# First block's attention: query and key produced turned for four token tiles at once, with the rotary halves swapped by transfers

## What was changed

Query and key are now made turned: the weights' 128 columns are the stationary operand and four tiles (512 tokens) the moving one, so that one product gives 128 rows of query or key for four windows. Eight such products serve four windows; the first eight stand ahead of the first window and two more are made in each of the first twelve steps. ScalarE takes a product out of PSUM with its bias, four transfers of 32 partitions each bring the swapped halves into a second tile, and the rotary step is a product with the cosine, one with the sine (on VectorE, every second one on GpSimd) and a sum. The eight transposes of query and key in each window are gone. Values are still made per window. The value product with the probabilities stands behind the next window's scores, and its result goes to other PSUM banks than the scores. Only the first two of the eight opening products are done in fp32. Four tiles are normalised before the first product, where it was one. GpSimd makes most rests of the split weights. The jobs on the modulation vectors are seven, where they were eight, and go through two buffers. The small tiles kept for the whole program are placed in another order and the base of the second block's operands is rounded to 512 bytes plus a fixed residue. The cut diff:

```diff
--- before.py
+++ after.py
...
-        self.ident = mem.sb("ident", [P, P])
         self.half = mem.sb("half", [P, 1])
         self.eps = mem.sb("eps", [P, 1])
+        self.scale, self.bvs = mem.sb("scale", [P, 32]), mem.sb("bvs", [P, C])
+        self.m16 = mem.sb("m16", [P, 16])
+        self.ident = mem.sb("ident", [P, P])
...
+        rows_odd = m.chunk("rows_odd")
+        group_rows = [w2_first, rows_odd]
+        heads_odd = m.sb("heads_odd", [P, 2, C, D])
+        heads = [(w1_first.raw_hi, w1_first.raw), (heads_odd[:, 0], heads_odd[:, 1])]
+        ev = m.sb("ev", [P, 2, D])
+        sw = m.sb("sw", [P, 2, D])
         v = m.sb("v", [P, 2, D])
...
+        def qks(w):
+            return [QK + 2 * w, QK + 2 * w + 1] if 0 <= w < N - K else []
+        SEQ = [("qk", n) for n in range(QK)] + [("v", 0)]
+        for w in range(N + 1):
+            SEQ += [("v", w + 1)] * (w + 1 < N) + [("qk", n) for n in qks(w)] + [("out", w - 1)] * (w > 0)
...
+            def swap(n):
+                p = n % 2
+                sp.wait_ge(ev_done, n + 1)
+                wait(sp, rope_done[p], n // 2)
+                for q in range(4):
+                    to, of = slice(32 * q, 32 * q + 32), slice(32 * (q ^ 1), 32 * (q ^ 1) + 32)
+                    sp.dma_start(sw[to, p], ev[of, p]).then_inc(swap_loaded[p], 16)
...
+            def rest(n, hi, columns):
+                c = weights.chunks[n]
+                pool.wait_ge(weights.hi_done, hi)
+                pool.tensor_tensor(c.lo[:, :, columns], c.raw[:, :, columns], c.hi[:, :, columns].bitcast(F32),
+                                   ALU.subtract).then_inc(weights.lo_done, 1)
+            def turned_by_sin(n):
+                p = n % 2
+                if n < 2:
+                    pool.wait_ge(const_loaded, 48)
+                pool.wait_ge(swap_loaded[p], 64 * (n // 2 + 1))
...
+            rest(1, 3, slice(0, D))
+            for t in range(K, 2 * K):
+                spread(t)
+            turned_by_sin(0)
+            rest(2, 4, slice(0, D))
+            turned_by_sin(2)
+            turned_by_sin(4)
+            turned_by_sin(6)
+            made_product(pool, "qk", 1)
+            rest(0, 2, slice(0, D // 2))
...
+            def evacuate(n):
+                part = n % QK
+                p = n % 2
+                made_product(act, "qk", n)
+                if n == 0:
+                    act.wait_ge(turned_done, 2)
+                if n > 1:
+                    act.wait_ge(cos_done, n - 1)
+                    act.wait_ge(swap_loaded[p], 64 * (n // 2))
+                at = COL["b_q0" if part < C else "b_k0"] + part % C
+                act.activation(ev[:, p], bank("qk", n), ACT.Identity, bias=cols[:, at:at + 1],
+                               scale=DH ** -0.5 if part < C else 1.0).then_inc(ev_done, 1)
...
+                if w > 0:
+                    act.wait_ge(pv_mm, w)
+                    if w > 1:
+                        made_product(act, "out", w - 2)
+                    act.activation(oh[:], ps_t[:, 0, :].rearrange("p (c t) -> p c t", c=C), ACT.Copy).then_inc(oh_done, 1)
+                if w == N:
+                    return
+                if w in (N - K + 1, N - K + 2):
+                    next_weights.round_hi(act, w - (N - K + 1))
...
+                for n in qks(w):
+                    evacuate(n)
+                for i in range(2):
+                    act.wait_ge(prt_mm, 2 * w + 1 + i)
+                    if i == 0:
+                        wait(act, pv_mm, w)
+                    act.activation(prt[:, 4 * i:4 * i + 4], ps_t[:, i, :].rearrange("p (h t) -> p h t", h=4),
+                                   ACT.Copy).then_inc(prt_out, 1)
...
+            def by_cos(n):
+                if n == 0:
+                    dve.wait_ge(const_loaded, 48)
+                dve.wait_ge(ev_done, n + 1)
+                if n >= 2 * QK and n % QK == 0:
+                    dve.wait_ge(score_mm, K * (n // QK - 1))
+                dve.tensor_tensor(*with_table(head_tile(n), ev[:, n % 2], cos), ALU.mult).then_inc(cos_done, 1)
+            def by_sin(n):
+                p = n % 2
+                dve.wait_ge(swap_loaded[p], 64 * (n // 2 + 1))
+                dve.tensor_tensor(*with_table(sw[:, p], sw[:, p], sin), ALU.mult).then_inc(sin_done[p], 1)
+            def rope(n):
+                p = n % 2
+                dve.wait_ge(cos_done, n + 1)
+                dve.wait_ge(sin_done[p], n // 2 + 1)
+                dve.tensor_tensor(head_tile(n), head_tile(n), sw[:, p], ALU.add).then_inc(rope_done[p], 1)
+            def value_out(w):
+                made_product(dve, "v", w)
+                wait(dve, pv_mm, w - 1)
+                dve.tensor_tensor(v[:, w % 2], bank("v", w), bv[:], ALU.add).then_inc(v_done, 1)
...
+            for c in range(C):
+                split_first(c)
+            right = slice(D // 2, D)
+            dve.wait_ge(weights.hi_done, 1)
+            dve.tensor_tensor(wqkv[0].lo[:, :, right], wqkv[0].raw[:, :, right], wqkv[0].hi[:, :, right].bitcast(F32),
+                              ALU.subtract).then_inc(right_lo, 1)
+            by_cos(0)
+            by_cos(1)
+            by_sin(1)
+            rope(1)
+            by_cos(2)
+            normalise(4)
+            rope(0)
...
+            def step(w):
+                dve.wait_ge(score_mm, w + 1)
+                dve.tensor_reduce(negmax[:], ps_s[:].rearrange("p a (h k) -> p (a h) k", k=P), AX.X, ALU.max,
+                                  negate=True).then_inc(max_done, 1)
+                if w > 0:
+                    rest_of_output(w - 1)
+                if w > 1:
+                    finish_window(w - 2)
+                if w in PREP_AT:
+                    normalise(PREP_AT[w])
+                if w + 1 < N:
+                    value_out(w + 1)
+                for i in range(2):
+                    heads_ = slice(4 * i, 4 * i + 4)
+                    dve.wait_ge(exp_done, 2 * w + i + 1)
+                    dve.reciprocal(rsum[:, heads_], sums[:, heads_]).then_inc(rsum_done, 1)
+                    dve.wait_ge(rsum_done, 2 * w + i + 1)
+                    dve.tensor_tensor(pr[:, heads_], pr[:, heads_], rsum[:, heads_].unsqueeze(2).to_broadcast([P, 4, P]),
+                                      ALU.mult).then_inc(pr_done, 1)
+                    if w in WEIGH_AT and i == 0:
+                        weigh(WEIGH_AT[w], (0, 1))
+                for n in qks(w)[:1]:
+                    by_cos(n)
+                if w in WEIGH_AT:
+                    weigh(WEIGH_AT[w], (2, 3))
+                if w in (N - K + 1, N - K + 2):
+                    next_weights.rest_lo(dve, w - (N - K + 1))
+                for n in qks(w)[1:]:
+                    by_cos(n)
+                    by_sin(n)
+                    rope(n)
+                for n in qks(w)[:1]:
+                    rope(n)
+                if w in PREP_AT:
+                    split_rows(PREP_AT[w])
+                if w in WEIGH_AT:
+                    finish_job(WEIGH_AT[w])
+                if w == 10:
+                    finish_job(len(PARTS))
+            for w in range(N):
+                step(w)
...
+            def two_in_fp32():
+                pe.wait_ge(weights.loaded[0], 16)
                 for c in range(C):
...
...
+                    pe.wait_ge(affine_done, c + 1)
+                    for n in range(2):
+                        mm = pe.matmul(bank("qk", n), wqkv[0].raw[:, c, n * P:(n + 1) * P], hf_first[:, c, :], start=c == 0, stop=c == C - 1)
+                        if c == C - 1:
+                            mm.then_inc(prod_mm, 1)
...
+            def head_product(n):
+                b, part = divmod(n, QK)
+                h, l = group_rows[b % 2].parts
+                w = wqkv[part // C]
+                at = slice(part % C * P, (part % C + 1) * P)
+                if n == 2:
+                    pe.wait_ge(right_lo, 1)
+                if n in (C, QK):
+                    pe.wait_ge(weights.lo_done, 1 if n == C else 3)
+                if part == 0:
+                    pe.wait_ge(hl_done, K * (b + 1))
+                free_bank("qk", n)
                 for c in range(C):
-                    if n == 0:
-                        pe.wait_ge(first_chunk, c + 1) if c < C - 1 else pe.wait_ge(affine_done, 1)
-                    mm = pe.matmul(ps_mm[:, n % 2, :], hf_first[:, c, :], wqkv[n].raw[:, c, :], start=c == 0, stop=c == C - 1)
-                mm.then_inc(qkv_mm, 1)
+                    if n == 2:
+                        pe.wait_ge(hl_done, c + 1)
+                    mm = triple(pe, bank("qk", n), [x_[:, c, at] for x_ in w.parts], (h[:, c, :], l[:, c, :]), c == 0, c == C - 1)
+                mm.then_inc(prod_mm, 1)
...
-                if live(w2, N):
-                    wait(pe, rope_done, w2 + 1)
-                    wait(pe, prt_out, 2 * w2)
-                    for i in range(2):
-                        for c in range(C):
```

(212 more changed lines are left out.)

598 lines of the change are left out of this document (219 added, 379 removed).

## What the kernel has to compute

```python
x = _rmsnorm(group_x, scale1)
x = x * (1 + sc_msa) + sh_msa              # sc, sh, g: silu(context) @ W_ada + b_ada, split in six
xw = x.reshape(B * nw, WIN, D)             # WIN = 128
qkv = xw @ W_qkv + b_qkv
q, k, v = jnp.split(qkv, 3, axis=-1)
q = _rope(q.reshape(B * nw, WIN, H, DH))   # x * cos + concat([-x2, x1]) * sin, halves of 32
k = _rope(k.reshape(B * nw, WIN, H, DH))
v = v.reshape(B * nw, WIN, H, DH)
scores = jnp.einsum('bqhd,bkhd->bhqk', q, k) / jnp.sqrt(jnp.float32(DH))
attn = jax.nn.softmax(scores, axis=-1)
o = jnp.einsum('bhqk,bkhd->bqhd', attn, v).reshape(B, L, D)
o = o @ W_out + b_out
x = res + g_msa * o
```

## The kernel as it stood

| | |
|---|---|
| Time, median of 2 runs | 1021.33 us (1020.12 to 1022.54) |
| The profiled execution | 1029.17 us |
| Span of its slowest core (6) | 1027.3 us |
| Spans of the other cores | 1012.1 to 1025.7 us |
| Mean granted clock, cores 0 to 5 / 6 and 7 | 0.992 to 0.997 / 0.967 |
| Busy PE / DVE / ACT / POOL (core 6) | 97% / 63% / 41% / 28% |
| Chain that ended last: PE / DVE / DMA | 88% / 4% / 3% |

### Profiler output for the unedited kernel

The page is one execution under the profiler, slowest core; times in us unless marked ns, Lnnn a source line. Parts: engine busy times, 40 slices in busy tenths (PEclk is TensorE's granted clock), DMA queues, the critical chain, the costliest instruction groups (busy, mean ns, idle before and its releaser), DMA issues.

```text
span 1027.3 us, 13337 instructions; the slowest of 8 cores (1012.1 to 1027.3 us)
## 1 busy us (share of the span) xinstructions
PE 995.9 (97%) x5011; PEld 730.8 (71%) x5011; DVE 642.7 (63%) x943; ACT 424.6 (41%) x1004; POOL 283.7 (28%) x213
## 2 busy tenths in 40 slices
PE   6799999999999999999999999999999999999997
PEld 3588787787787888888888888887878644444343
DVE  2887876778774563324424335546979866666795
ACT  3354434365654431221222113234442466666674
POOL 0011001021201130202202110232240299998602
PEclk9888888999999999999999999999999999999998
DMA  8904121321222900210120042089877505210201
GB/s 251 270 27 126 31 62 32 113 66 52 71 85 71 267 14 7 77 37 10 52 62 11 11 142 74 1 159 194 155 143 161 121 1 100 56 41 1 53 1 41
DMA packets 44106, 83.44 MB, mean 81 GB/s; under 512 B 4330, under 2 KB 4798, under 8 KB 43843
## 3 DMA queue, kind: packets, MB, share of 16 engines
q1 hardware_dynamic: 41924, 78.48, 29.3%
q10 hardware_dynamic: 2118, 4.11, 2.0%
HBM read 58.84 MB, written 15.80 MB: 73 GB/s over the span
## 4 chain that ended last, share of the span: by engine, by line
PE 88%; DVE 4%; DMA 3%; ACT 2%; SPq 1%; issue 1%; POOL 0%; DVEq 0%; ACTq 0%
PE psum L72 20%; PE psum L74 19%; PE psum L73 19%; PE psum L1715 7%; PE psum L1156 6%; PE psum L1736 6%; PE psum L1720 2%; DMA qkv_xw<-x 2%; PE psum L732 2%; PE psum L771 2%; PE psum L713 2%; DMA win_wqkv_raw<-in_w_qkv 2%; PE psum L750 1%; PE psum L697 1%; ACT win_pr L428 1%
## 5 line engine op out<-in xcount | busy, mean ns | idle before, releaser
L1175 DVE TENSOR_REDUCE all_mx<-psum 128x1 f32<-128x512 f32 x256 | 161.6, 683 | 50.8 <-PE psum L1156 50.2
L1649 ACT ACTIVATE l_prob<-psum 128x512 f32<-128x512 f32 x256 | 130.9, 613 | 59.3 <-PE psum L1715 58.9
L982 DVE CAST ff_gh<-ff_g 128x512 fp32r<-128x512 f32 x64 | 34.8, 544 | 176.5 <-ACT ff_g L946 173.9
L946 ACT ACTIVATE ff_g<-psum,l_cols 128x512 f32<-128x512 f32 x64 | 44.1, 690 | 241.8 <-PE psum L74 241.8
L1628 POOL TENSOR_TENSOR l_acc<-l_acc,l_prob 128x2048 f32<-128x2048 f32 x27 | 126.4, 4681 | 7.6 <-ACT l_prob L1649 4.2
L72 PE MATMUL psum<-l_rows_hi,l_w_lo 128*128 128x512 f32 x208 | 82.6, 397 | 0.0
L74 PE MATMUL psum<-l_rows_hi,l_w_hi 128*128 128x512 f32 x208 | 81.3, 391 | 0.0
L73 PE MATMUL psum<-l_rows_lo,l_w_hi 128*128 128x512 f32 x208 | 81.3, 391 | 0.0
L72 PE MATMUL psum<-win_wqkv_hi,win_hl 128*128 128x512 f32 x180 | 78.0, 434 | 0.8 <-issue 0.8
L1156 PE MATMUL psum<-all_kst,all_qst 96*128 96x512 f32 x192 | 74.7, 408 | 1.9 <-DVE all_mx L1175 1.1
L72 PE MATMUL psum<-ff_w_hi,ff_gl 128*128 128x512 f32 x192 | 75.7, 394 | 0.0
(11 more groups left out here) (241 smaller groups left out, 2149.3 us busy)
## 6 DMA issues: line engine op xcount, KB each, us to landing
ff_w_raw<-in_w_ff SPq DMA_DIRECT2D x5, 1024.0 KB, 18.4
win_xw<-in_x SPq DMA_DIRECT2D x16, 256.0 KB, 3.7
win_xres<-in_x SPq DMA_DIRECT2D x16, 256.0 KB, 2.9
x<-win_xo SPq DMA_DIRECT2D x16, 256.0 KB, 2.2
ff_xw<-x SPq DMA_DIRECT2D x16, 256.0 KB, 2.7
ff_xres<-x SPq DMA_DIRECT2D x16, 256.0 KB, 5.4
x<-ff_xo SPq DMA_DIRECT2D x16, 256.0 KB, 2.1
qkv_xw<-x SPq DMA_DIRECT2D x16, 256.0 KB, 6.4
```

Source lines behind the costliest of these rows:

```text
L946: act.activation(g[:, c_ % 2], ps_f[c_ % 2], ACT.Gelu_apprx_tanh, bias=cols[:, COL["b_ff1"] + c_:COL["b_ff1"] + c_ + 1]).then_inc(gelu_don ...
L982: dve.tensor_copy(gh[:, p], g[:, p]).then_inc(gh_done, 1)
L1175: dve.tensor_reduce(self.mx[:, p, col:col + 1], self.bank(at), AX.X, ALU.max).then_inc(self.done, 1)
L1649: act.activation(prob[:, kt % RING, h], ps_st[:, count(item, U, HG * kt + h) % BANKS, :], ACT.Exp).then_inc(exp_done, 1)
```

## Measured

New time over old: 1.0335, so slower.

The changed kernel takes 1056.33 us (median of 11 runs) against 1021.17 us for the kernel before in runs beside it: 1.0335 times, 95% interval 1.0299 to 1.0371. It is slower by 35 us. In some executions the cores of one die show a lower granted clock and the time is longer (1121.5 and 1127.0 us here); ratios leave these out. The profiled execution took 1053.78 us; its slowest core (4) spans 1051.9 us.

A forecast was written before the change was run, and what follows sets the result against it. The prediction took TensorE to bound the window stage. Transposes 16, jobs 2, opening 4 and lining up operands 4, less 4 for waits, gave 22 us, to about 999; it said 998 for lower-clock cores, between 978 and 1018.

The forecast's parts named there:

- TensorE sets the pace: Window stage: TensorE busy 39.35 of 40 us, VectorE 32.08; TensorE time removed counts if VectorE, ScalarE and transfers keep up.
- The eight transposes give 1.00 us: Window stage: dropping query and key transposes saves 1.00 us in each of sixteen windows, 16 us.
- transposes, jobs and pace together: Gains of 16 us from transposes, about 2 from two dropped row-form jobs, 4 from shorter product pace by lining up operands.
- The opening gains 4 us: Opening: eight independent products, only two in fp32, fill TensorE's idle 4.0 and 3.1 us; estimated gain 4 us.
- Waits of the late swaps and of the last windows: Last four windows wait some 0.5 to 1 us each, plus late swaps in steps with jobs; together a 4 us loss.
- strongest way to slower: Fixed-order eviction, transfers, sine and sum make VectorE late: twelve steps lose 3 us each, 36 against 22 gained, 1035 us.
- slower by over 2%: Whole kernel: outcome given chance 0.07, against 0.57 for faster by over 2% and 0.36 for within 2%.
- Lining up operands gives 4 us: Products here and in later stages: aligned operands may shorten their pace; 4 us taken, unpriced by any row, wide spread.

## Review

### Why the prediction was wrong

The forecast was 998 us (978 to 1018), faster by about 22 us. Measured were 1056 us, slower by 35.

**The main cause.** The swap of the rotary halves by transfers sits on the critical chain. For each product of query or key, SyncE issues four transfers one after the other, 0.5 to 0.6 us each, and the last has landed 2.0 us after its issue began. Then come sine and sum, and VectorE, which works in a fixed order, reaches late what TensorE waits for. On the slowest core VectorE waited 67.5 us for swapped tiles.

With the transfers left out, TensorE was busy in all 110 us from 90 to 200 on a core at full clock. The kernel took 1005.2 us in a run in which all cores had a mean granted clock of 0.982 to 0.989 (in three more runs, in which four to six cores had 0.93 to 0.96, it took 1021 to 1042). So the transfers cost about 51 us, and what is left of the change gains 13 to 16. With the transfers left out of the opening alone the kernel took 1041.0 us: 15 of the 51 us lie in the opening and 36 in the twelve steps that each make two products. The time between the first and the last scores says the same: 242.3 us with transfers in the steps, 206.7 without any. With one transfer per swap instead of four, the same bytes but the halves not exchanged, the kernel took 1029.8 us, so the issues beyond the first are worth at least 26 us (its slowest cores had a clock of 0.96, and the two at 0.988 and 0.989 spanned 1003 and 1009 us). These are differences of a few runs each, the 1005.2 is a single one, and the kernel before moved by 2.5 us between the series.

**Point by point.**

- *TensorE sets the pace as long as the transfers keep up, so what counts is TensorE time taken out of a step.* True for the kernel before, no longer for the changed one: TensorE's idle time grew from 31 to 74 us (span less busy time); without the transfers it was 39. The step that failed was to take it for granted that the transfers keep up.
- *The eight transposes give 1.00 us in each of sixteen windows, 16 us.* Right in kind and size. Without the transfers a step without a job took 14.6 us on a core at full clock, where the kernel before took 15.8: 1.2 us, a part of which is the shorter pace named below. TensorE's busy time over the whole kernel was 957.2 us (clock 0.987), where a core of the kernel before at a clock of 0.997 had 980.1. These 23 us are close to the 22 that the forecast had for transposes, jobs and pace together.
- *The opening gains 4 us.* Wrong by its sign. Two products are 5.5 us of matmuls, and their swaps took some 10 us (blocks of issues started at 53.2, 62.8 and 73.4 us), as a swapped tile can't be filled again before its sum is made. The first scores started at 82.8 us; without transfers at 67. That is the 15 us above. Even without transfers TensorE idled some 7 us more than before in all (39 us for 32 on a core at a like clock), which ate a part of the 23.
- *Waits of the late swaps and of the last windows cost 4 us together.* This is the term that was mis-sized most: the late swaps alone cost about 36 us. The prediction had this very sum as its strongest way to slower (3 us in each of twelve steps, 36 us, 1035 us), but gave slower by over 2% only 0.07, and even there it kept the opening as a gain. It read no price for a transfer from the profile's page, where one of 256 KB already took 2.1 us or more to land, and never laid four issues, a landing, a sine and two sums behind the eviction of the second product.
- *Lining up operands gives 4 us.* Not separated from the rest. The pace of the turned products was 0.227 us where it had been 0.234 (161.76 to 166.97 us, 23 matmuls) in one group of tiles and 0.231 in the other; at 36 products a window that is 2 to 4 us, an estimate. That the placement of the tiles is the reason isn't shown. The stages behind the last scores took 720 us before and 721 to 724 after, so nothing was gained there.

**What made it worse.** After waits TensorE was granted a lower clock. After one of 2.98 us the granted clock was 0.55 over the next 3.8 us, near the lower of the two levels; the scores took 2.04 us and the value product 1.82, where the kernel before took 1.16 and 1.09 in a step without a wait. In the stretch from 40 to 60 us, with 9.5 us of work in 20, it was 0.67. All cores of the changed kernel ran at a mean of 0.957 to 0.974, where six of eight had been at 0.992 or more; with the transfers left out four cores rose to 0.985 to 0.988.

The other four kept 0.96, and that isn't idle time in the steps: from 90 to 200 us one of them was busy throughout at a granted clock of 0.81, where a core of the same run had 1.00. It took 229.8 us from first to last scores for the other's 206.7. The kernel before shows the same on two cores of its profiled execution (busy in all of 60 to 180 us, at 0.81), which spanned 1026 and 1027 us where the others spanned 1012 to 1018. While the transfers set the pace this costs nothing (cores 0 and 1 of the changed kernel had it and spanned 1036 and 1045 us, no longer than the others); with them gone it sets the slowest core. Why some cores have it and not others, and whether the idle opening brings it on, is open.

**The rival that fell.** GpSimd's long subtractions (4.6 us each) held up single operations of VectorE: a normalisation of 0.48 us took 4.71. With those subtractions on VectorE the kernel took 1051.7 us, so this was worth at most 4.6 us, and the intervals of the two ratios to the kernel before overlap.

**A second thought that fell.** A fixed price per issue, taken from four and one issue per swap, does not hold. One swap for two products halves the issues and took 1068.8 us, since the chain behind the second eviction stayed at four issues and a landing and the first product now waited too. Eight issues per swap took 1157 to 1175 us, as sixteen issues in a step occupied the queue for 11.2 us.

### What to carry to other kernels

A layout change that takes transposes off the bounding engine pays only if what replaces them is not longer as a chain: add up eviction, each issue on its queue, landing and the dependent operations behind the last product of a step, and compare it with the work that can stand in between. Small transfers issued one after the other cost their issues in series, so fewer, larger ones help only where they shorten the chain behind the last producer. Where an engine follows a fixed order, one late operand holds back all that stands behind it.

### What the runs showed of the hardware

- An issue of a 64 KB transfer between two tiles in SBUF occupies SyncE's queue for 0.5 to 0.6 us, and the data have landed 2.0 us after the issue began; with 128 KB or 256 KB it is 2.3 us. Four times the bytes cost 0.3 us, three more issues 1.8 us (148.09 to 149.91).
- A VectorE operation that starts beside a long one of GpSimd can last as long as that one: 4.71 us instead of 0.48, with one source tensor. An addition with two sources took 1.60 us instead of 0.69 beside a GpSimd product of 1.62 us (45.1 to 46.8 us).
- After 2.98 us without matmuls the granted clock was 0.55 over the next 3.8 us (155.10 to 158.90), and 1.00 from 158.90 to 165.00.
- A core can be granted 0.81 for over 100 us with TensorE busy throughout, while another core of the same run has 1.00: 600 matmuls for 701 between 90 and 200 us, without transfers in both.
